# Deformable sampling on TensorE: batched transposes, products in tiles of 32 tokens, and a new split of the elementwise work between the engines

## What was changed

- TensorE no longer alternates: it does the 16 transposes of two units, and then the 16 products of the two units before them. The weights have 4 buffers and their transposes 4.
- Each product is cut into four, of 32 tokens each (four times the matmuls, of 32 columns of weights each, with the same 88 moved columns).
- The y distances are made by ScalarE in the step that takes their absolute value (four instructions, one a row of the strip, with the row in the bias), for a whole tile at a time from the second tile on; GpSimd's subtraction is gone, and its mask product is done for a whole tile at a time likewise.
- Of nine units of a half tile, VectorE makes the weights of the seventh, and GpSimd those of the other eight.
- The transposition of the finished core of a tile is moved by one unit and stands between transposes and products, with a wait of its own.

```diff
@@ -603,7 +603,11 @@
 OPENING = 2 * UP
-TURN_AT = 5
+TURN_AT = 4
+BATCH = 2
+WBUF, TBUF = 4, 2 * BATCH
+SIDE, AHEAD = 6, 5
+MT_COLS = 32
@@ -662,11 +666,11 @@
         hx = ph.sb("hx", [P, 2, HPT, W])
-        hd = ph.sb("hd", [P, 2, HPT, STRIP])
-        hy = ph.sb("hy", [P, 2, HPT, STRIP])
+        hd = ph.sb("hd", [P, 2, 2 * HPT, STRIP])
+        hy = ph.sb("hy", [P, 2, 2 * HPT, STRIP])
         pick = ph.sb("pick", [P, 2, HPT, NS])
-        wgt = ph.sb("wgt", [P, 3, UP, STRIP, W])
-        wgt_t = ph.sb("wgt_t", [P, 2, UP, P])
+        wgt = ph.sb("wgt", [P, WBUF, UP, STRIP, W])
+        wgt_t = ph.sb("wgt_t", [P, TBUF, UP, P])
         picked = ph.sb("picked", [P, HPT, GC, NS])
@@ -699,6 +703,25 @@
             return hx[:, i % 2, after_opening(i, piece):(piece + 1) * PP]
+        HALVES = [(0, 1), (1, 2)] + [(2 * t, 2 * t + 2) for t in range(1, NT)]
+        def rows_of_halves(j):
+            first, end = HALVES[j]
+            t = first // 2
+            at, num = first % 2 * HPT, (end - first) * HPT
+            return t, slice(at, at + num), [om[:, t, axis * GP + at:axis * GP + at + num] for axis in (1, 2)]
+        def made_by_pool(n):
+            return n // HU * (HU - 1) + n % HU + (0 if n % HU > SIDE else 1)
+        def factors(n):
+            i, u = n // HU, n % HU
+            at = i % 2 * HPT + u * UP
+            return (hx[:, i % 2, u * UP:(u + 1) * UP, :].unsqueeze(2).broadcast_to([P, UP, STRIP, W]),
+                    hy[:, i // 2 % 2, at:at + UP, :].unsqueeze(3).broadcast_to([P, UP, STRIP, W]))
@@ -760,38 +783,35 @@
-                def turn(n, p):
-                    if p == 0:
-                        pe.wait_ge(wgt_ready, n + 1)
-                        if n < 2:
-                            pe.wait_ge(om_read, 4 * n + 3)
-                        else:
-                            pe.wait_ge(evacuated, n - 1)
-                    last = pe.transpose(flip[n % 2][:, p, :], wgt[:, n % 3, p].rearrange("t r x -> t (r x)"), const(cst, "ident"))
-                    if p == UP - 1:
-                        last.then_inc(flipped, 1)
-                def product_of(n, p):
-                    if p == 0:
-                        if n == 0:
-                            pe.wait_ge(om_read, NT)
-                            pe.wait_ge(edges, 2)
-                        pe.wait_ge(evacuated, n + 1)
-                        if n >= 2:
-                            pe.wait_ge(picked_ready, n - 1)
-                        if n in turn_core:
-                            flip_core(turn_core[n], n % 2)
-                        if n in mix_core:
-                            project_core(mix_core[n], n % 2)
-                    g = (n % TU * UP + p) // PT
-                    last = pe.matmul(val[n % 2][:, p, 0:SC], wgt_t[:, n % 2, p, :], vs[:, g].rearrange("p c k -> p (c k)"), start=True, stop=True)
-                    if p == UP - 1:
-                        last.then_inc(val_ready, 1)
+                def turn(n):
+                    if n % HU == SIDE:
+                        pe.wait_ge(side_ready, n // HU + 1)
+                    else:
+                        pe.wait_ge(wgt_ready, made_by_pool(n))
+                    if n < 2:
+                        pe.wait_ge(om_read, 4 * n + 3)
+                    else:
+                        pe.wait_ge(evacuated, n - 1)
+                    for p in range(UP):
+                        last = pe.transpose(flip[n % 2][:, p, :], wgt[:, n % WBUF, p].rearrange("t r x -> t (r x)"), const(cst, "ident"))
+                    last.then_inc(flipped, 1)
+                def product_of(n):
+                    if n == 0:
+                        pe.wait_ge(om_read, NT)
+                        pe.wait_ge(edges, 2)
+                    pe.wait_ge(evacuated, n + 1)
+                    if n >= 2:
+                        pe.wait_ge(picked_ready, n - 1)
+                    for p in range(UP):
+                        g = (n % TU * UP + p) // PT
+                        for a in range(0, P, MT_COLS):
+                            last = pe.matmul(val[n % 2][a:a + MT_COLS, p, 0:SC], wgt_t[:, n % TBUF, p, a:a + MT_COLS], vs[:, g].rearrange("p c k -> p (c k)"), start=True, stop=True)
+                    last.then_inc(val_ready, 1)
...
                 def flip_core(t, s):
+                    if t:
+                        pe.wait_ge(added, t)
                     if t in Located.TILES[0]:
@@ -803,12 +823,20 @@
-                for n in range(units + 2):
-                    for p in range(UP):
-                        if n < units:
-                            turn(n, p)
-                        if n >= 2:
-                            product_of(n - 2, p)
+                for b in range(0, units + BATCH, BATCH):
+                    if b < units:
+                        for n in range(b, b + BATCH):
+                            turn(n)
+                    if b:
+                        for n in range(b - BATCH, b):
+                            if n in turn_core:
+                                pe.wait_ge(picked_ready, n - 1)
+                                flip_core(turn_core[n], n % 2)
+                            if n in mix_core:
+                                pe.wait_ge(picked_ready, n - 1)
+                                project_core(mix_core[n], n % 2)
+                        for n in range(b - BATCH, b):
+                            product_of(n)
                 pe.wait_ge(added, CH // TILE)
@@ -866,18 +894,22 @@
-                def hat_y(i):
-                    d = hd[:, i % 2]
-                    act.wait_ge(dy_ready, i + 1)
-                    act.activation(d, d, ACT.Abs).then_inc(dabs_ready, 1)
-                    act.wait_ge(dabs_ready, i + 1)
+                def hat_y(j):
+                    t, some, (py, _) = rows_of_halves(j)
+                    d = hd[:, t % 2, some]
+                    act.wait_ge(located.row_ready, part(2 * t))
+                    if t >= 2:
+                        act.wait_ge(hy_ready, t)
+                    for r in range(STRIP):
+                        act.activation(d[:, :, r], py, ACT.Abs, scale=-1.0, bias=const(cst, "iota_r", r, 1)).then_inc(dabs_ready, 1)
+                    act.wait_ge(dabs_ready, (j + 1) * STRIP)
                     act.activation(d, d, ACT.Relu, scale=-1.0, bias=1.0).then_inc(hd_ready, 1)
...
                     act.wait_ge(flipped, n + 1)
-                    if n >= 2:
-                        act.wait_ge(val_ready, n - 1)
-                    act.activation(wgt_t[:, n % 2], flip[n % 2], ACT.Copy).then_inc(evacuated, 1)
+                    if n >= TBUF:
+                        act.wait_ge(val_ready, n - TBUF + 1)
+                    act.activation(wgt_t[:, n % TBUF], flip[n % 2], ACT.Copy).then_inc(evacuated, 1)
@@ -905,8 +937,8 @@
                     if i + 1 < 2 * NT:
-                        if u == 2:
-                            hat_y(i + 1)
+                        if u == 2 and (i == 0 or i % 2):
+                            hat_y(1 if i == 0 else (i + 1) // 2 + 1)
                         elif 2 < u < 3 + 2 * PIECES:
@@ -925,40 +957,35 @@
-                def distance_y(i):
-                    pool.wait_ge(located.row_ready, part(i))
-                    pool.tensor_tensor(hd[:, i % 2], points(om, i, 1).unsqueeze(2).broadcast_to([P, HPT, STRIP]),
-                                       const(cst, "iota_r").unsqueeze(1).broadcast_to([P, HPT, STRIP]), ALU.subtract).then_inc(dy_ready, 1)
-                def masked(i):
-                    pool.wait_ge(hd_ready, i + 1)
-                    if part(i) == 1:
+                def masked(j):
+                    t, some, (_, logits) = rows_of_halves(j)
+                    pool.wait_ge(hd_ready, j + 1)
+                    if part(2 * t) == 1:
                         pool.wait_ge(located.exp_ready, 1)
...
                         pool.wait_ge(located.share_ready, 1)
-                    pool.tensor_tensor(hy[:, i % 2], hd[:, i % 2], points(om, i, 2).unsqueeze(2).broadcast_to([P, HPT, STRIP]), ALU.mult).then_inc(hy_ready, 1)
+                    pool.tensor_tensor(hy[:, t % 2, some], hd[:, t % 2, some], logits.unsqueeze(2).broadcast_to([P, some.stop - some.start, STRIP]), ALU.mult).then_inc(hy_ready, 1)
...
                     if u == 0:
-                        pool.wait_ge(hy_ready, i + 1)
+                        pool.wait_ge(hy_ready, i + 1 if i < 2 else i // 2 + 2)
                     if (n + 1) * UP <= OPENING:
...
                         pool.wait_ge(hx_ready, i * PIECES + ((u + 1) * UP - 1) // PP + 1)
-                    if n >= 3:
-                        pool.wait_ge(flipped, n - 2)
-                    pool.tensor_tensor(wgt[:, n % 3], hx[:, i % 2, u * UP:(u + 1) * UP, :].unsqueeze(2).broadcast_to([P, UP, STRIP, W]),
-                                       hy[:, i % 2, u * UP:(u + 1) * UP, :].unsqueeze(3).broadcast_to([P, UP, STRIP, W]), ALU.mult).then_inc(wgt_ready, 1)
-                distance_y(0)
```

(31 more changed lines are left out.)

## The computation

```python
px = loc_x * Wp - 0.5
py = loc_y * Hp - 0.5
x0 = jnp.floor(px)
y0 = jnp.floor(py)
wx = px - x0
wy = py - y0
...
v = ((1 - wy) * (1 - wx))[..., None] * gather(y0i, x0i) + ((1 - wy) * wx)[..., None] * gather(y0i, x0i + 1) + (wy * (1 - wx))[..., None] * gather(y0i + 1, x0i) + (wy * wx)[..., None] * gather(y0i + 1, x0i + 1)
out = (v * mask[..., None]).sum(4)
```

## The kernel as it stood

| what | value |
| --- | --- |
| time, median of 3 runs | 615.49 us (614.72 to 636.81) |
| span of the profiled execution, slowest core | 615.8 us (the eight cores 611.0 to 615.8) |
| mean granted TensorE clock | 0.978 to 0.989 over the cores |
| TensorE busy | 566.2 us (92%) |
| VectorE busy | 464.2 us (75%) |
| ScalarE busy | 369.8 us (60%) |
| GpSimd busy | 364.2 us (59%) |

### Its profile

How to read it: one execution, slowest core, us unless ns; L and a number is a source line. 1 busy time by engine, 2 the same in 40 slices (tenths; PEclk the granted TensorE clock), 3 DMA queues, 4 the chain that set the end, 5 groups by cost and what they waited for, 6 DMA issues and landing times. The chain is left out here.

```text
span 615.8 us, 15590 instructions; the slowest of 8 cores (611.0 to 615.8 us)
## 1 busy us (share of the span) xinstructions
PE 566.2 (92%) x5704; PEld 510.9 (83%) x5704; DVE 464.2 (75%) x652; ACT 369.8 (60%) x516; POOL 364.2 (59%) x224
## 2 busy tenths in 40 slices
PE   8979999999999999999999999988999766888876
PEld 7549999999999999999999999965787444566565
DVE  2768999999999999879888887756762685163645
ACT  3787677569657657756765774454665633363255
POOL 1059999999999999999999998210101322002010
PEclk8989999999999999999999999999999998799999
DMA  8100000000000000000000000065000000071000
GB/s 232 54 0 1 3 2 1 2 2 2 3 2 1 1 2 3 1 1 3 2 1 3 2 2 2 1 209 202 0 2 18 2 5 4 1 266 78 2 2 18
DMA packets 2521, 17.44 MB, mean 28 GB/s; under 512 B 784, under 2 KB 1168, under 8 KB 1936
## 3 DMA queue, kind: packets, MB, share of 16 engines
q1 hardware_dynamic: 2448, 16.45, 8.1%
HBM read 16.19 MB, written 0.26 MB: 27 GB/s over the span
## 5 line engine op out<-in xcount | busy, mean ns | idle before, releaser
L790 PE MATMUL l_banks<-l_vs,l_wgt_t 128*128 128x88 f32 x2304 | 345.3, 259 | 0.7 <-DVE l_picked L1051 0.4
L790 PEld LDWEIGHTS l_banks<-l_vs,l_wgt_t 128*128 128x128 f32 x2304 | 343.5, 191 | 1.8 <-issue 1.6
L950 POOL TENSOR_TENSOR l_wgt<-l_hx,l_hy 128x1024 f32<-128x1024 f32 x144 | 313.8, 2201 | 16.8 <-PE l_banks L772 12.2
L772 PE MATMUL l_banks<-cst,l_wgt 128*128 128x128 f32 x1152 | 311.6, 273 | 1.0 <-ACT l_wgt_t L880 1.0
L880 ACT ACTIVATE l_wgt_t<-l_banks 128x1024 f32<-128x1024 f32 x144 | 147.4, 1024 | 113.2 <-PE l_banks L790 111.2
L772 PEld LDWEIGHTS l_banks<-cst,l_wgt 128*128 128x128 f32 x1152 | 202.6, 176 | 1.8 <-issue 1.8
L1051 DVE TENSOR_TENSOR l_picked<-l_banks,l_pick 128x704 f32<-128x704 f32 x144 | 127.2, 884 | 29.7 <-PE l_banks L790 28.8
L1057 DVE TENSOR_REDUCE l_core<-l_picked 128x8 f32<-128x792 f32 x128 | 123.4, 965 | 0.0
L1019 DVE TENSOR_TENSOR l_hx<-l_om,cst 128x1152 f32<-128x1152 f32 (+1 forms) x32 | 48.1, 1505 | 0.0
L862 ACT ACTIVATE l_hx<-l_hx 128x1152 f32<-128x1152 f32 (+1 forms) x32 | 36.7, 1147 | 5.0 <-DVE l_hx L1019 4.5
L867 ACT ACTIVATE l_hx<-l_hx 128x1152 f32<-128x1152 f32 (+1 forms) x32 | 36.6, 1144 | 0.2
(11 more groups left out here) (419 smaller groups left out, 793.5 us busy)
## 6 DMA issues: line engine op xcount, KB each, us to landing
bands<-in_bands SPq DMA_DIRECT2D x1, 6144.0 KB, 21.6
conv<-in_conv SPq DMA_DIRECT2D x1, 4096.0 KB, 17.5
late<-in_late SPq DMA_DIRECT2D x1, 2496.0 KB, 14.1
conv<-in_conv SPq DMA_DIRECT2D x1, 1024.0 KB, 6.3
x<-in_x SPq DMA_DIRECT2D x2, 256.0 KB, 4.4
cst<-in_cst SPq DMA_DIRECT2D x1, 374.5 KB, 7.7
early<-in_early SPq DMA_DIRECT2D x1, 344.0 KB, 6.1
rows<-in_rows SPq DMA_DIRECT2D x1, 344.0 KB, 6.6
```

Source lines behind the costliest of these rows:

```text
L772: last = pe.transpose(flip[n % 2][:, p, :], wgt[:, n % 3, p].rearrange("t r x -> t (r x)"), const(cst, "ident"))
L790: last = pe.matmul(val[n % 2][:, p, 0:SC], wgt_t[:, n % 2, p, :], vs[:, g].rearrange("p c k -> p (c k)"), start=True, stop=True)
L950: pool.tensor_tensor(wgt[:, n % 3], hx[:, i % 2, u * UP:(u + 1) * UP, :].unsqueeze(2).broadcast_to([P, UP, STRIP, W]), hy[:, i % 2, u * UP ...
```

## On the chip

Run time went up by 7.7%.

The changed kernel takes 663.21 us (median of 4 runs, 661.06 to 664.55) against 616.55 us for the kernel before: 1.0766 times, 95% interval 1.0723 to 1.0809, some 47 us slower. All of the loss lies in the sampling stage: VectorE's first pick of a strip starts at 51.3 us in both traces, its last at 399.1 us before and at 444.9 us after.

The account below looks back on a forecast made before the run. VectorE was to become the limit: early tiles some 5 us longer, later ones up to 3 us in 40 shorter, 3 us allowed for waits. The stage falls from 344 to about 337 us, giving 608 us, range 601 to 618.

Parts of the forecast that it names:

- the step that let it fill idle time: Sampling stage, VectorE: 16 weight products, 21 us in sum, fit beside its 313 us, so 334 of 344 us are needed.
- ScalarE carries its extra instructions off the path: Sampling stage: ScalarE, busy 226 of 344 us, takes its added instructions without lengthening the stage.
- 3 us for waits of batches: Sampling stage: with two product rooms and batches of two, some VectorE waits for TensorE remain; 3 us allowed.
- TensorE's unit: Sampling stage: eight transposes 0.96 us plus tiled products 1.04 us make 2.0 us a unit against 2.39.
- The rival: Sampling stage: bursts of products keep VectorE's 31 us of gaps and 21 us come on top, 636 us; chance 0.08.

## Afterwards

### Why the prediction was wrong

The prediction was 608 us, 1% faster; the measured time was 663 us, 7.7% slower. Its reading of before held: TensorE set the pace, and VectorE, GpSimd and TensorE were all nearly full. It also said that VectorE would become the limit. What failed:

- **Main cause: the work moved to VectorE. Its size was wrong, and so was the step that let it fill idle time.** The prediction took 1.34 us for each of 16 weight products, 21 us in sum, and laid them into VectorE's 31 us of gaps: 313 + 21 = 334 us of a stage of 344, so that TensorE's gain could still make the stage 7 us shorter. The products took 2.01 us, 32.2 us in sum. Begun with GpSimd idle, one took 1.21 us; in the others VectorE stood in line until a GpSimd product that reads SBUF too had ended, and then took 1.08 us more. And the gaps did not take the work up: a sum with one input, 1.21 us each and 19.3 us in all, put in the same place while GpSimd made all weights, cost 16 us. With the weights given back to GpSimd alone the changed kernel fell from 1.077 to 1.033 times the kernel before, some 27 us; with only this part put into the kernel before, that one rose to 1.050 times. The estimate was scaled from the mean of an operation (1,505 ns) that already held such waits, but few of them.
- **Left out: VectorE's x distances** went from 1,505 to 1,852 ns, another 11 us of its busy time. With all weights on GpSimd, in the same order of transposes and products, they took 1,915 ns, so this came with the order and not with the moved weights.
- **Second cause: "ScalarE carries its extra instructions off the path", and 3 us for waits of batches.** ScalarE was busy 226 of 344 us before, and its share said nothing about its order. In batches the copies of transposes run up to four units ahead of VectorE's picks; ScalarE then met its next instruction, the absolute value of x distances that VectorE makes between picks, before these were there. It stood 82.9 us there against 4.5 before, and the copies behind it held TensorE's transposes. With that work issued two units later (and GpSimd making all weights) the ratio fell from 1.033 to 1.0015, some 19 us; with VectorE's weights left in place the same edit took it from 1.077 to 1.048.
- **TensorE's unit: 2.0 us predicted, 2.23 measured.** Its transposes were right: 0.96 us for eight predicted, 0.95 measured. The prediction counted a tiled product as 4 records of an estimated 33 ns, 32 a unit, 1.04 us. The profile records each float32 product twice, as its 2,304 records for 1,152 products before had shown. It is 64 records of 20 ns, 1.29 us. So two errors partly cancelled, by luck: 64 records of 33 ns would have been 2.1 us. TensorE's gain was 0.16 us a unit and not 0.4, so at most 23 us over 144 units, and only where nothing else held it.
- **The rival was right in kind.** "Bursts keep VectorE's gaps and the 21 us come on top, 636 us": the gaps stayed (34 of 384 us on core 6 from 56 to 440 us, against 31 of 344), and what came on top was 37 us of busy time and not 21. It was given a chance of 0.08. That bursts are what keeps the gaps isn't shown: with the weights alone moved, in the alternating order, 22 us of 366 stayed idle and some 31 us were lost all the same.
- **y distances:** no cost off the path, as said. With these alone put into the kernel before, and the added buffers, it took 1.0002 times as long (0.998 to 1.002).

Part of the slowest core's time is its clock. In the profiled run cores 0 and 1 show a granted clock that stood at 0.81 from 46 to about 205 us, between the two levels of 1.2 and 2.4 GHz (0.5 and 1.0) that all other stretches show, and they span 662.4 and 662.8 us, the other six 651.5 to 658.0 us. By the medians of the eight cores (655.1 us after, 630.9 us with the weights back on GpSimd, 613.0 us before) the two causes are 24 and 18 us of 42. What lowered the clock stays open: in the 4 us before it fell, TensorE was busy for all of them on cores 0 and 1, but also on cores 2, 3, 4 and 7, which never went to 0.81.

### What to carry to other kernels

- Where three engines are each over nine tenths full (99, 93 and 91% here), moving work from one to another pays only if the one that receives it has real room. Price it on the receiver, with the waits for a shared port: take the shortest recorded length as the work, and expect up to the other engine's whole instruction on top: a product of 1.21 us was recorded with up to 2.95 us here, beside GpSimd products of 1.91 us.
- An in-order engine that is two thirds busy can still hold the others: when the order of one engine changes, check for each in-order queue how far its instructions now run ahead of what they wait for.
- Cut a product into column tiles only where many products of that form stand in a row; each change between whole and tiled costs more (about 0.14 us, an estimate) than the tiles of one product save (0.06 us).

### What the runs showed of the hardware

- A whole transpose alternating with one product in four tiles took 0.55 us, against 0.28 us in batches of 16 and 0.30 us for the alternation with whole products.
- Sixteen products of 128 x 128 by 88 columns in float32 took 3.54 us whole and 2.57 us in tiles of 32: cutting by four saved 27%.
- VectorE's product of two SBUF inputs with 1,024 elements took 1.21 us with GpSimd idle. Begun inside a GpSimd product, it ended 1.08 us after that product did, so that it was recorded with up to 2.24 us in the changed kernel. A sum with one input of the same size took 1.203 to 1.212 us, though 14 of 16 began inside a GpSimd product.
- In the profiled run of the changed kernel two cores of one die stood at a granted clock of 0.81 for 159 us, while the other two of that die did not.
